# Eight-core transformer kernel: the keys for the maxima summed from PSUM, and four pieces of side work moved

**Profiler page.** How to read it: one execution, slowest core, us unless ns; L and a number is a source line. 1 busy time by engine, 2 the same in 40 slices (tenths; PEclk the granted TensorE clock), 3 DMA queues, 4 the chain that set the end, 5 groups by cost and what they waited for, 6 DMA issues and landing times.

```text
span 483.8 us, 7719 instructions; the slowest of 8 cores (480.7 to 483.8 us)
## 1 busy us (share of the span) xinstructions
PE 456.0 (94%) x2909; PEld 242.9 (50%) x2909; DVE 285.8 (59%) x545; ACT 255.2 (53%) x384; POOL 317.5 (66%) x187
## 2 busy tenths in 40 slices
PE   3989999999999999999999999999997999978995
PEld 2555454545445454545545445444553463534895
DVE  6775565656556565646566565665469445693433
ACT  4764556555565546555555655645444655422654
POOL 4448777896978699598969979897985936000000
PEclk9999999999999999999999999999999979999998
DMA  3200000201020200104110100100003900000000
GB/s 109 44 13 0 2 13 22 59 3 34 2 44 2 35 24 8 34 2 83 2 34 25 12 24 2 35 2 23 22 2 84 262 4 1 2 0 0 2 1 11
DMA packets 30936, 13.08 MB, mean 27 GB/s; under 512 B 17450, under 2 KB 27828, under 8 KB 30900
## 3 DMA queue, kind: packets, MB, share of 16 engines
q1 hardware_dynamic: 30900, 12.60, 11.6%
HBM read 12.34 MB, written 0.19 MB: 26 GB/s over the span
## 4 chain that ended last, share of the span: by engine, by line
PE 82%; DVE 11%; ACT 3%; issue 1%; DMA 1%; POOL 1%; SPq 0%; DVEq 0%; POOLq 0%
PE pv L410 25%; PE scores L389 15%; PE mx L343 9%; DVE maxima L791 4%; PE misc L321 3%; PE misc L447 3%; DVE stats_half L1041 2%; PE misc L420 2%; PE misc L323 2%; PE scores L395 2%; PE misc L322 2%; PE A_half L1597 2%; PE B_half L1597 1%; PE B_half L1469 1%; DVE y L836 1%
## 5 line engine op out<-in xcount | busy, mean ns | idle before, releaser
L1031 POOL TENSOR_TENSOR key_sum<-key_sum,probs 128x1024 f32<-128x1024 f32 (+1 forms) x96 | 223.0, 2323 | 20.9 <-ACT probs L642 10.3
L791 DVE TENSOR_REDUCE maxima<-mx 128x2 f32<-128x1024 f32 x120 | 146.8, 1223 | 97.1 <-PE mx L343 97.0
L642 ACT ACTIVATE probs<-scores 128x1024 f32<-128x1024 f32 x128 | 124.3, 1023 | 84.6 <-PE scores L389 72.2
L410 PE MATMUL pv<-probs,v 128*64 128x512 f32 x512 | 123.7, 605 | 0.0
L343 PE MATMUL mx<-ka,q_hi 64*128 64x512 f32 x248 | 63.5, 508 | 2.3 <-DVE maxima L791 0.9
L410 PEld LDWEIGHTS pv<-probs,v 128*64 128x64 f32 x512 | 31.1, 136 | 57.4 <-issue 46.1
L389 PE MATMUL scores<-q_hi,kd_hi 64*128 64x512 f32 x256 | 54.0, 417 | 0.0
L389 PE MATMUL scores<-q_lo,kd_hi 64*128 64x512 f32 x256 | 50.7, 390 | 0.0
L389 PE MATMUL scores<-q_hi,kd_lo 64*128 64x512 f32 x256 | 50.6, 389 | 0.0
L343 PEld LDWEIGHTS mx<-ka,q_hi 64*128 64x128 f32 x248 | 23.4, 185 | 43.3 <-DVE maxima L791 23.1
L1031 POOL TENSOR_TENSOR key_sum<-probs 128x1024 f32<-128x1024 f32 (+1 forms) x16 | 36.9, 2308 | 5.5 <-ACT probs L642 5.5
(11 more groups left out here) (341 smaller groups left out, 649.8 us busy)
## 6 DMA issues: line engine op xcount, KB each, us to landing
inv_sum<-inv_sums SPq DMA_DIRECT2D x28, 128.0 KB, 3.2
w_raw<-in_L_ffn_W_dram SPq DMA_DIRECT2D x8, 256.0 KB, 6.3
w<-in_L_ffn_W_dram SPq DMA_DIRECT2D x8, 256.0 KB, 7.0
w_raw<-in_L_attn_W_qkv_dram SPq DMA_DIRECT2D x8, 128.0 KB, 3.2
sum_cols<-row_sum SPq DMA_DIRECT2D x56, 1.0 KB, 1.7
x<-in_L_attn_data_dram SPq DMA_DIRECT2D x4, 128.0 KB, 3.0
probs<-in_L_attn_W_qkv_dram SPq DMA_DIRECT2D x2, 256.0 KB, 5.9
w_out<-in_L_attn_W_out_dram SPq DMA_DIRECT2D x1, 512.0 KB
```

The source lines that it names most:

```text
L410: last = nc.tensor.matmul(pv[HALF[h], :], v[:, kt, cols], probs[:, u % RING, h, :], start=kt == 0, stop=kt == KEY_TILES - 1)
L642: nc.scalar.activation(probs[:, u % RING, :, :], scores[u % 2][:, :, :], ACT.Exp, scale=HD ** -0.5).then_inc(s["exp_done"], 1)
L791: nc.vector.tensor_reduce(maxima[:, i // 2, :, i % 2], mx[:, :, :], X, ALU.max).then_inc(s["mx_free"], 1)
L1031: nc.gpsimd.tensor_tensor(key_sum[half % 2][:, heads, :], old, probs[:, u % RING, heads, :], ALU.add).then_inc(s["keys_added"], 1)
```

**Starting point.**

- time, median of 3 runs: 485.75 us (483.71 to 486.02)
- profiled execution: its time, its span: 485.83 us, 483.8 us
- TensorE busy: 456.0 us, 94%
- VectorE busy: 285.8 us, 59%
- ScalarE busy: 255.2 us, 53%
- GpSimd busy: 317.5 us, 66%
- share of the chain of waits on TensorE: 82%
- granted TensorE clock, by core: 0.99 to 0.992

**Computes.**

```python
# x: (2, 1024, 128); 16 heads of 64
qkv = layernorm(x) @ W_qkv + b_qkv
scores = einsum('nqhd,nkhd->nhqk', q, k)
attention = softmax(scores / sqrt(64), axis=3)      # over 1024 keys
out = einsum('nhql,nlhd->nqhd', attention, v).reshape(n, l, 1024)
x = x + layernorm(out @ W_out + b_out)
# ... then an expert layer, a linear attention and a second expert layer, untouched by the change
```

**Change tried.** The projection `ka` goes. The chained keys now lie in one tile of seven blocks of 256 columns: three differences, then the plain block 0, then the sums that VectorE makes from `misc` and the block before (blocks 1 to 3 of the plain leading keys), out of which the maxima's matmuls read. The key projections move from periods 3 and 6 to periods 0 and 1, the second of them behind the weighing; VectorE takes a late key or query projection behind the first maximum of the next period. The row sums move ahead of the weighing in periods 1 and 5 and the second query projection behind it; the reciprocal is taken one period sooner. The remainder of the weights of the stages from the third on is made by GpSimd and no longer by VectorE.

```diff
+KEY_BLOCKS = 7
+
+
+def block(n):
+
+    return slice(n * OWN, (n + 1) * OWN)
+
+
+def lead_block(k):
+
+    return block((k - 1) % 4)
+
+
+def lead_tile(kt):
+
+    at = lead_block(kt // 2).start + kt % 2 * P
+    return slice(at, at + P)
+
+
+def sum_block(k):
+
+    return block(3 + k)
...
     if p == 0:
-        early = [("ka", st + 1, 0)] if nxt else []
+        early = [("kd", st + 1, 0)] if nxt else []
+        late = [] if st else [("bias_row", 0)]
     elif p == 1:
-        early = [("ka", st + 1, 1)] if nxt else []
-        late = [("sum", 2 * st - 1)] if st else []
+        early = [("sum", 2 * st - 1)] if st else []
+        late = [("kd", st + 1, 1)] if nxt else []
     elif p == 2:
         early = [("q", st + 1, 0)] if nxt else []
-        late = [("proj", 2 * st - 2)] if st else [("bias_row", 0)]
+        late = [("proj", 2 * st - 2)] if st else []
     elif p == 3:
-        early = [("kd", st + 1, 0)] if nxt else []
+        early = [("v", 2 * st)] if st < PAIRS // 2 else []
         late = [("row", 2 * st + 1)]
-    elif p == 4:
-        early = [("v", 2 * st)] if st < PAIRS // 2 else []
     elif p == 5:
-        early = [("q", st + 1, 1)] if nxt else []
-        late = [("sum", 2 * st)] if nxt else [("token_sum", 2 * st)]
+        early = [("sum", 2 * st)] if nxt else []
+        late = [("q", st + 1, 1)] if nxt else [("token_sum", 2 * st)]
     elif p == 6:
-        early = [("kd", st + 1, 1)] if nxt else []
         if not nxt:
             second = [("token_proj", 2 * st)]
         late = [("proj", 2 * st - 1)] if st else [("bias_wide", 0)]
...
-        q_hi, q_lo, kd_hi, kd_lo, ka = ([sb(f"{name}{b}", [P, TOKENS], F32R) for b in range(2)]
-                                        for name in ("q_hi", "q_lo", "kd_hi", "kd_lo", "ka"))
+        q_hi, q_lo, kd_lo = ([sb(f"{name}{b}", [P, TOKENS], F32R) for b in range(2)]
+                             for name in ("q_hi", "q_lo", "kd_lo"))
+        keys = [sb(f"keys{b}", [P, KEY_BLOCKS * OWN], F32R) for b in range(2)]
+        first_keys = sb("first_keys", [P, TOKENS], F32R)
...
-                    last = nc.tensor.matmul(out[:, h, :], q_hi[st % 2][HALF[h], tok], ka[st % 2][HALF[h], C[kc]],
-                                            start=True, stop=True)
+                    of = (first_keys[HALF[h], C[kc]] if st == 0 else
+                          keys[st % 2][HALF[h], sum_block(2 * kc).start:sum_block(2 * kc + 1).stop])
+                    last = nc.tensor.matmul(out[:, h, :], q_hi[st % 2][HALF[h], tok], of, start=True, stop=True)
...
-                    taken(("ka", st, 1))
+                    pe.wait_ge(s["misc_free"], in_misc[("kd", st, 1)] + 1)
...
-                    nc.scalar.activation(kd_hi[st % 2][:, 0:WIDE], ps[:, 0:WIDE], ACT.Identity, bias=b_qk[:, st, 1:2])
-                    last = nc.scalar.copy(kd_hi[st % 2][:, WIDE:BANK], ps[:, WIDE:BANK])
+                    nc.scalar.activation(keys[st % 2][:, lead_block(0)], ps[:, 0:WIDE], ACT.Identity,
+                                         bias=b_qk[:, st, 1:2])
+                    last = nc.scalar.copy(keys[st % 2][:, lead_block(1)], ps[:, WIDE:BANK])
                 else:
-                    last = nc.scalar.copy(kd_hi[st % 2][:, C[1]], ps[:, :])
+                    last = nc.scalar.copy(keys[st % 2][:, lead_block(2).start:lead_block(3).stop], ps[:, :])
                 last.then_inc(s["k_lead"], 1)
...
             def rest_k(name):
                 _, st, c = name
-                hi, lo = kd_hi[st % 2], kd_lo[st % 2]
+                of, lo = keys[st % 2], kd_lo[st % 2]
                 dve.wait_ge(s["k_lead"], 2 * st + c + 1)
                 if c == 0:
                     nc.vector.scalar_tensor_tensor(out=lo[:, 0:WIDE], in0=misc[:, 0:WIDE], scalar=b_qk[:, st, 1:2],
-                                                   in1=hi[:, 0:WIDE].bitcast(F32), op0=ALU.add, op1=ALU.subtract)
-                    last = nc.vector.tensor_tensor(lo[:, WIDE:BANK], misc[:, WIDE:BANK], hi[:, WIDE:BANK].bitcast(F32),
-                                                   ALU.subtract)
+                                                   in1=of[:, lead_block(0)].bitcast(F32), op0=ALU.add, op1=ALU.subtract)
+                    nc.vector.tensor_tensor(lo[:, WIDE:BANK], misc[:, WIDE:BANK], of[:, lead_block(1)].bitcast(F32),
+                                            ALU.subtract)
+                    last = add_key_block(st, 1)
                 else:
-                    last = nc.vector.tensor_tensor(lo[:, C[1]], misc[:, :], hi[:, C[1]].bitcast(F32), ALU.subtract)
+                    nc.vector.tensor_tensor(lo[:, C[1]], misc[:, :],
+                                            of[:, lead_block(2).start:lead_block(3).stop].bitcast(F32), ALU.subtract)
+                    add_key_block(st, 2).then_inc(s["key_block_added"], 1)
+                    dve.wait_ge(s["key_block_added"], st)
+                    last = add_key_block(st, 3)
                 last.then_inc(s["misc_free"], 1)
+
+            def add_key_block(st, k):
+
+                of = keys[st % 2]
+                return nc.vector.tensor_tensor(of[:, sum_block(k)], misc[:, (k % 2) * WIDE:(k % 2 + 1) * WIDE],
+                                               of[:, sum_block(k - 1)].bitcast(F32), ALU.add)
...
+            behind_first = []
             for n, (first, second, early, late) in enumerate(every):
-                for name in first:
+                for name in first + behind_first:
                     fetch(name)
-                if n % UNIT_PERIODS == 3 and 7 <= n < 7 + UNIT_PERIODS * NORMAL:
-                    invert((n - 7) // UNIT_PERIODS)
+                if n % UNIT_PERIODS == 2 and 6 <= n < 6 + UNIT_PERIODS * NORMAL:
+                    invert((n - 6) // UNIT_PERIODS)
                 for name in second:
                     fetch(name)
-                if n % PERIODS == 7 and n // PERIODS + 2 <= LAST:
-                    split_weights(n // PERIODS + 2)
-                for name in early + late:
+                behind_first = [name for name in late if name[0] in ("kd", "q")]
+                for name in early + [name for name in late if name not in behind_first]:
...
+                    if kt == 7 and half % 2 and half // 2 + 2 <= LAST:
+                        pool.wait_ge(s["w_hi_ready"], half // 2 + 3)
+                        nc.gpsimd.tensor_tensor(w_lo[:, :, :], w_raw[:, :, :], w_hi[:, :, :].bitcast(F32), ALU.subtract
+                                                ).then_inc(s["w_split"], 1)
```

More of the change, by code:

```diff
@@ L386, in score @@
                 restart = kt < 2
-                for part, (keys, queries) in enumerate(((kd_hi, q_hi), (kd_hi, q_lo), (kd_lo, q_hi))):
+                lead, rest = keys[b][:, lead_tile(kt)], kd_lo[b][:, tok]
+                for part, (k_part, queries) in enumerate(((lead, q_hi), (lead, q_lo), (rest, q_hi))):
                     for h in range(2):
-                        last = nc.tensor.matmul(out[:, h, :], keys[b][HALF[h], tok], queries[b][HALF[h], C[c]],
+                        last = nc.tensor.matmul(out[:, h, :], k_part[HALF[h], :], queries[b][HALF[h], C[c]],
                                                 start=restart and part == 0, stop=not restart and part == 2,
@@ L500, in beside @@
                     project_v(take(name), name[1], 1).then_inc(s["misc_full"], 1)
-                elif what == "ka":
+                else:
                     pe.wait_ge(s["w_split"], name[1] + 1)
-                    project_hi(take(name), name[1], name[2]).then_inc(s["misc_full"], 1)
-                else:
                     project_qk(take(name), what, name[2]).then_inc(s["misc_full"], 1)
@@ L597, in keys_for_maxima @@
             def keys_for_maxima(ps, st, kc):
-                return nc.scalar.activation(ka[st % 2][:, C[kc]], ps[:, :], ACT.Identity, bias=b_qk[:, st, 1:2])
+                return nc.scalar.activation(first_keys[:, C[kc]], ps[:, :], ACT.Identity, bias=b_qk[:, st, 1:2])
             def lead_q(name):
@@ L656, in fetch @@
                     lead_k(name)
-                elif what == "ka":
-                    keys_for_maxima(got(name), name[1], name[2]).then_inc(s["misc_free"], 1)
                 elif what == "v":
@@ L989, in rest_v_weights, with rest_q, rest_k @@
                                         ).then_inc(s["wv_split"], 1)
-            def rest(lo, all_of_it, hi, c, name):
-                pool.wait_ge(s["misc_free"], in_misc[name] + 1)
-                nc.gpsimd.tensor_tensor(lo[0][:, C[c]], all_of_it[c], hi[0][:, C[c]].bitcast(F32), ALU.subtract
+            def rest_q(c):
+                pool.wait_ge(s["misc_free"], in_misc[("q", 0, c)] + 1)
+                nc.gpsimd.tensor_tensor(q_lo[0][:, C[c]], whole_q[c], q_hi[0][:, C[c]].bitcast(F32), ALU.subtract
                                         ).then_inc(s["first_lo"], 1)
+            def rest_k(c):
+                pool.wait_ge(s["misc_free"], in_misc[("kd", 0, c)] + 1)
+                if c == 0:
```

(18 more changed lines are left out.)

**Predicted.** TensorE was taken as the bound, with no idle stretch worth the name in the eight attention stages. 485.75 - 6.0 + 6.6 = 486.4 us, less up to 1 us for VectorE and the tail, taken as 485.5; range 481.8 to 488.3 us.

**Outcome.** Change in run time: +0.48%.

The kernel after takes 487.87 us (median of six executions) against 485.55 us before on the same chip: ratio 1.0048, 95% interval 1.0033 to 1.0064. On a second chip the same two kernels stood at 487.88 and 485.37 us, ratio 1.0052 (1.0032 to 1.0073). So it is slower by 2.3 to 2.5 us. One of the six executions, in which the clock of a whole die was disturbed, stands in that first median alone; the other five took 487.32 to 488.26 us, and all ratios and all other times here are without such executions.

What follows compares the result with a forecast made beforehand.

Steps and rivals of the forecast that it cites:

- leaving out 14 key projections: Two single-pass key projections in each of seven stages on TensorE, 0.43 us each: gives back 6.0 us.
- the query projection in period 2: TensorE reaches it 2.25 us into period 2, misc is free at 3.2 us: stall about 0.95 us, seven stages, 6.6 us.
- the idle time of GpSimd: 32.5 us ahead of the normalising product; the earlier reciprocal shortens it, but TensorE hardly waited for the key sums.
- all seven stages were taken for alike: Period 2's stall of about 0.95 us, read from one stage's times, was counted in seven stages, 6.6 us.
- the first key projection, in period 0: Has room enough before the next user of misc and stalls nothing, like the late query projection.
- A credit that was not there: VectorE freed of the remainder at the stage's edge and earlier key sums at the tail may give back up to 1 us.

**Why the prediction was wrong.**

The forecast was 485.5 us, a shade faster; measured were 487.87 us, slower by 2.3 us. The main cause: in the first stage TensorE stands idle for 2.10 us before a product that the change moved there, its clock falls meanwhile on some cores, and the slowest core pays for it; with that gap filled the kernel took 485.69 us, beside 487.88 us unfilled.

*What held.* It said that leaving out 14 key projections gives back 6.0 us, and that the query projection in period 2 would wait about 0.95 us for the PSUM bank `misc` in seven stages, 6.6 us in all. The trace after has seven waits of 0.98 us, 6.8 together, and from the second stage on a stage is at most 0.1 us longer than before. With that query projection behind the weighing and nothing left out, the kernel took 481.7 to 481.9 us; with the two new sums of VectorE left out 481.68 us and a wait of 0.19 us. With both waits gone a stage from the second on is 0.8 us shorter than before, where two projections less make 0.86 us, and the kernel took 479.58 us, 6.1 us less than before by the ratio. So the projections were worth nearly their six microseconds, and a wait that the change itself brought took them back. That the idle time of GpSimd cost nothing fits as well: 32.5 us of it went to 0.0, and no stage got shorter by more than the projections.

*The step that failed: all seven stages were taken for alike.* The sum looked at a stage in the middle and said that the first key projection, in period 0, has room enough and stalls nothing. In period 0 of the first stage there is no weighing yet, and the change had put the bias product (16 small matmuls into `misc`) there, right behind that key projection; the diff has this move. TensorE waits 2.10 us for `misc`, where it had waited 0.90 us for a maximum. With the later wait of 0.98 us and two projections less (2 x 0.43 us) that makes 2.10 + 0.98 - 0.90 - 0.86 = 1.3 us; the first stage went from 42.20 to 43.45 us.

*And a cost that the sum had no term for, the main cause of the measured loss.* During that wait TensorE's granted clock falls on some cores to its lower level (1.2 GHz) and stays there for 3.4 us. On the slowest core of the profiled execution it is at 0.50 from 35.40 us on while TensorE still stands idle, and the bias product, begun at 35.51, runs 3.41 us in place of 1.91. It was three of eight cores in that execution, and a core so hit had a first stage of 44.9 to 45.1 us. With the place in the order unchanged but the gap filled by eight matmuls that do nothing, no core of the profiled execution had the drop and the kernel took 485.69 us, 1.0006 of before; the unchanged kernel after beside it took 487.88 us, 1.0052. So 2.2 of the 2.5 us that the slowest core lost on that chip went when only the idleness was taken away. With the bias product back in its old period the wait was 0.42 us, the clock stayed up on all eight cores, and the kernel took 484.98 us.

The Trainium skill's page TensorE: Matmul & The Clock Gate, section What's actually happening, says that a gate passes half or all of the pulses of a 2.4 GHz clock, by how busy TensorE has been of late. The traces agree as to the two levels, a granted clock of 0.50 and 1.00 in these stretches.

The clock is not all that the change cost, and the slowest core's time hides the rest. With the gap filled the first stage is still 1.2 us longer than before and the mean over the cores 0.9 us slower (483.1 for 482.1 us), but the slowest core only 0.3 us by the medians. Part of this was made up behind the attention, where the mean over the cores was 116.5 us in place of 117.6 us in the profiled executions. That the time of 487.87 us still lies in the range of 481.8 to 488.3 us is luck: neither the first stage nor the clock was in the sum.

*A credit that was not there.* Up to 1 us was taken off for VectorE freed of the weights' remainder and for a shorter tail; without it the forecast would have been 486.4 us. That remainder had taken VectorE 1.1 to 1.54 us in the six cases beside GpSimd's key sums, and 0.42 us in the one case with GpSimd idle (kernel before, slowest core):

```profile
L736 DVE TENSOR_TENSOR w_lo<-w_raw,w_hi x7: 419/1112/1544, 29.8 to 284.9; 128x256 fp32r<-128x256 f32 x7
```

On GpSimd it now takes 0.73 us. But no later stage got shorter by its going: stages 2 to 4 went from 43.49 to 43.57 us with a wait of 0.98 us in them, which is 0.90 us less without the wait, and the two projections are 0.86 of it. The new sums, with one input in PSUM and beside the same work of GpSimd, took 411 to 426 ns in all 21 cases.

The Trainium skill's page SBUF — State Buffer, section Who interferes with whom, says that a VectorE instruction with two SBUF inputs contends with a GpSimd one that reads SBUF, and that one with at most one SBUF input, outside the 2-port modes, does not. The durations above agree.

Behind the attention no shorter tail shows in the profiled execution: from the last weighing to the end 115.9 to 118.1 us after and 116.7 to 119.3 us before, by core, 117.6 us in the mean of both, with the granted clock of 390 to 420 us between 0.90 and 1.00.

*What stays open.* On one core the drop costs 1.5 us by the profile; the times say 2.0 to 2.2 us. The slowest core of the execution with the drop and that of the one without differ by 2.2 us: 1.45 us of it lie in the first stage, 0.3 us in a later start of the attention and 0.5 us behind the attention (118.1 for 117.6 us); whether these two have to do with the drop was not tested. Nor is it known why a wait of the same 2.10 us brings the drop on some cores and executions only: in one execution no core had it, and that one took 485.86 us, like before. And over all executions counted, 15 of 64 cores after and 14 of 80 with the gap filled had a mean granted clock of 0.995, but only 3 of 192 before; what the change does to the clock behind the attention is not explained.

**What to carry to other kernels.**

A buffer handed round in strict order has to be priced at each hand-over, and first where the pipeline is still filling: the instruction that hides the wait in the middle of the loop may not be there in the first period. When work is dropped and its replacement is put on the engine that frees the buffer, the time for which the buffer is held grows, and can cost as much as the work did; moving the next user behind a piece of work that doesn't need the buffer (here 1.9 us of weighing) recovered it, 479.58 us with both waits gone. A wait of two microseconds on TensorE should be counted with the chance that the clock falls during it, since the slowest of eight cores sets the time. And a time of the slowest core alone can hide part of a cost: look at every core's stages too.

**What the runs showed of the hardware.**

- In a single idle stretch of 2.10 us, some 3 us into the attention, the granted clock fell to the lower level on 3 of 8 cores in one execution and on none in another; in two runs with one other part changed and that stretch left, on 2 of 8. On cores 0 and 7 it was at 0.50 before the first matmul behind the stretch, and it stayed there for 3.4 us. With a wait of 0.42 us in that place and one of 0.84 us a period later, or with the stretch filled, it was on none of 8. The seven waits of 0.98 us between dense work never brought it: the granted clock from 39 to 366 us was 1.00 in every core of the kernel after.
- VectorE's remainder of the weights, 128 x 256 with both inputs in SBUF, took 0.42 us with GpSimd idle and up to 1.54 us beside its key sums; an instruction of the same size with an input in PSUM took 0.41 to 0.43 us beside the same GpSimd work.
